# The last row chunks moved behind the QKV stage, and unread dense matmuls in the column stage, of a retention block

## What was changed

A row chunk now comes four slots later in stage A (`ROWS_LAG`). Chunks whose slot would lie beyond the stage, the last four (12 to 15), move into the stage between, ahead of the column chunks, and share its three pairs of score banks and its two output banks; the stage then has 39 chunks instead of 35. Their wait for the V stores moves to the load of V. In stage C the 13 row chunks stand in consecutive slots, 0 to 12. In the stage between, TensorE also issues `idle_work` twice in a chunk, ahead of the waits for the products: two matmuls each, of 128x128 by 256 columns on weights that are in SBUF, into the output bank that the values overwrite.

```diff
+    ROWS_LAG = 4
+    def last_strip_of(i):
+        return (CH * (i % CHUNKS + 1) - 1) // STRIP
     def rows_slot(i):
-        return -(-CH * (i + 1) // STRIP)
+        return last_strip_of(i) + 1 + ROWS_LAG
...
     def last_slot(i):
-        return next((s for s in range(STRIPS) if last_chunk_of(min(s + 3, STRIPS - 1)) >= i), None) \
-            if i > last_chunk_of(3) else -1
+        needed = next(s for s in range(STRIPS) if last_chunk_of(min(s + 3, STRIPS - 1)) >= i)
+        return max(min(needed, i - last_chunk_of(3) - 1), -1)
...
     for i in range(CHUNKS):
-        assert rows_slot(i) not in A_SCORES
-        A_SCORES[rows_slot(i)] = i
+        if rows_slot(i) < STRIPS:
+            assert rows_slot(i) not in A_SCORES
+            A_SCORES[rows_slot(i)] = i
+    RING_FIRST = len(A_SCORES)
...
-    COL_CHUNKS = list(range(FIRST_COL, LAST_PASS)) + BEFORE_C
+    IDLE_WORK = 2
+    BETWEEN = list(range(RING_FIRST, LAST_PASS)) + BEFORE_C
...
         def pair_slot(i, j):
-            return (2 * (i - FIRST_COL) + j) % 3 if FIRST_COL <= i < LAST_PASS else j
+            return (2 * (i - RING_FIRST) + j) % 3 if RING_FIRST <= i < LAST_PASS else j
...
         def o_bank(i):
-            return t_bank if FIRST_COL <= i < LAST_PASS and i % 2 else o_one
+            return t_bank if RING_FIRST <= i < LAST_PASS and i % 2 else o_one
...
+            def o_free(b, i):
+                if i:
+                    pe.wait_ge(o_taken, chunk_no(b, i) - (1 if RING_FIRST < i <= LAST_PASS else 0))
+            def idle_work(b, i):
+                o_free(b, i)
+                for _ in range(IDLE_WORK):
+                    pe.matmul(o_bank(i)[:, 0:C], w_up[:, 0, 0, 0:P], w_up[:, 0, 1, 0:C],
+                              start=True, stop=True, skip_group_check=True)
             def values(b, i):
+                o_free(b, i)
                 pe.wait_ge(v_in[i % VBUF], nth(b, i, VBUF, CHUNKS_IMG))
...
                 for s in range(2, STRIPS):
                     a_slot(b, s)
-                values(b, A_VALUES[STRIPS])
-                scores(b, A_SCORES[STRIPS])
-                for i in COL_CHUNKS:
+                for i in BETWEEN:
                     scores(b, i)
-                    values(b, i - 1)
+                    if i > RING_FIRST or PENDING:
+                        idle_work(b, i - 1)
+                        values(b, i - 1)
+                    if i < LAST_PASS:
+                        idle_work(b, i)
                 last_stage(b, more, a_slot, lambda b, s: c_slot(b, s, more))
```

More of the change, by code:

```diff
@@ L91, in build @@
     C_VALUES[0] = BEFORE_C[-1]
-    COL_CHUNKS = list(range(FIRST_COL, LAST_PASS)) + BEFORE_C
-    assert max(A_SCORES) == STRIPS and max(C_VALUES) < STRIPS
+    IDLE_WORK = 2
+    BETWEEN = list(range(RING_FIRST, LAST_PASS)) + BEFORE_C
+    PENDING = [RING_FIRST - 1] if STRIPS in A_VALUES else []
+    assert max(C_VALUES) < STRIPS
     with ExitStack() as ctx:
@@ L309, in load_v @@
                 src = v_img[span].rearrange("l p c -> p l c") if d == ROWS else v_img[:, span]
+                if i <= FIRST_COL:
+                    last = last_strip_of(min(i, CHUNKS - 1))
+                    for u in range(max(last - 1, 0), last + 1):
+                        sp.wait_ge(v_out[u % 2], nth(b, u, 2, STRIPS))
                 if i >= VBUF:
@@ L329, in a_slot @@
                 if s in A_SCORES:
-                    for u in range(max(s - 2, 0), s):
-                        sp.wait_ge(v_out[u % 2], nth(b, u, 2, STRIPS))
                     load_v(b, A_SCORES[s])
@@ L433, in image @@
                     a_slot(b, s)
-                for i in COL_CHUNKS[:-1]:
+                for i in BETWEEN[:-1]:
                     add_direction(b, i)
@@ L485, in scores @@
                     pe.wait_ge(probs_done, b * 2 * CHUNKS_IMG + user + 1)
-                if i < FIRST_COL:
-                    pe.wait_ge(qkv_taken, taken_no(b, ((i + 1) * CH - 1) // STRIP, 1) + 1)
-                elif i == FIRST_COL:
+                if RING_FIRST <= i <= FIRST_COL:
                     pe.wait_ge(qkv_taken, taken_no(b, STRIPS, 0))
+                elif i < RING_FIRST:
+                    pe.wait_ge(qkv_taken, taken_no(b, last_strip_of(i), 1) + 1)
                 q, k = lines(q_img, i), lines(k_img, i)
@@ L496, in scores @@
                 last.then_inc(scores_done, 1)
+            def o_free(b, i):
[6 more added lines that the diff above has]
+                              start=True, stop=True, skip_group_check=True)
             def values(b, i):
+                o_free(b, i)
                 pe.wait_ge(v_in[i % VBUF], nth(b, i, VBUF, CHUNKS_IMG))
-                if i:
-                    pe.wait_ge(o_taken, chunk_no(b, i) - (1 if FIRST_COL < i <= LAST_PASS else 0))
                 pe.wait_ge(probs_done, (chunk_no(b, i) + 1) * 2)
@@ L728, in image @@
                     a_slot(b, s)
-                for i in [CHUNKS - 1] + COL_CHUNKS[:-1]:
+                for i in BETWEEN[:-1]:
                     store(b, i)
```

## What the kernel has to compute

```python
h = layer_norm(x, ln1_g, ln1_b)
q, k, v = split(h @ qkv_w + qkv_b)
qk_h = einsum('bnhwc,bnHwc->bnhHw', q, k) * decay_h[None, :, :, :, None]
out_h = einsum('bnhHw,bnHwc->bnhwc', qk_h, v)
qk_w = einsum('bnhwc,bnhWc->bnhwW', q, k) * decay_w[None, :, None, :, :]
out_w = einsum('bnhwW,bnhWc->bnhwc', qk_w, v)
x = x + ((out_h + out_w) * 0.5 @ proj_w + proj_b) * gamma
return x + gelu(layer_norm(x, ln2_g, ln2_b) @ ffn_w1 + ffn_b1) @ ffn_w2 + ffn_b2
```

## Baseline

| | before |
|---|---|
| median of 3 runs | 4076.82 us (4075.96 to 4103.57) |
| profiled execution | 4080.74 us, span 4078.6 us |
| TensorE matmul busy | 3872.1 us, 95% of the span |
| VectorE busy | 2461.2 us, 60% |
| ScalarE busy | 2003.1 us, 49% |
| chain that ended last | TensorE 88%, VectorE 5%, ScalarE, DMA and GpSimd 2% each |
| granted TensorE clock, 690 to 700 us (end of a stage A) | 1.00 |
| granted TensorE clock, 720 to 800 us (the stage between) | 0.50 |
| granted TensorE clock, 840 to 850 us (stage C) | 1.00 |

### Its profile

The page is one execution under the profiler, slowest core; times in us unless marked ns, Lnnn a source line. Parts: engine busy times, 40 slices in busy tenths (PEclk is TensorE's granted clock), DMA queues, the critical chain, the costliest instruction groups (busy, mean ns, idle before and its releaser), DMA issues.

```text
span 4078.6 us, 142350 instructions
## 1 busy us (share of the span) xinstructions
PE 3872.1 (95%) x61812; PEld 3635.9 (89%) x61812; DVE 2461.2 (60%) x7599; ACT 2003.1 (49%) x4114; POOL 1813.6 (44%) x1462
## 2 busy tenths in 40 slices
PE   7999999999999999999999999998999989999899
PEld 6888998889988999889998899987999879998798
DVE  5566655566555665556655566556665566655665
ACT  4525565255652556525564255642556425563355
POOL 1127732177322772227722277222772227722276
PEclk9969999599995999859998599986999869998699
DMA  3321223212232222322222222232223222232221
GB/s 100 99 83 58 83 83 92 81 59 82 83 94 83 60 79 86 92 81 60 79 93 88 77 65 76 91 91 74 72 72 100 86 67 80 72 98 83 71 73 59
DMA packets 436589, 326.80 MB, mean 80 GB/s; under 512 B 24576, under 2 KB 435456, under 8 KB 435968
## 3 DMA queue, kind: packets, MB, share of 16 engines
q1 hardware_dynamic: 435968, 317.70, 25.8%
HBM read 212.75 MB, written 104.86 MB: 78 GB/s over the span
## 4 chain that ended last, share of the span: by engine, by line
PE 88%; DVE 5%; ACT 2%; DMA 2%; POOL 2%; issue 1%; SPq 0%; ACTq 0%; DVEq 0%
PE ps L476 41%; PE ps L494 16%; PE ps L571 15%; PE ps L507 12%; PE ps L468 4%; DVE probs L828 3%; DMA v_rows<-shared 1%; DMA v_chunk<-v_rows 1%; ACT img L719 1%; POOL act_t L428 1%; ACT act_t L723 0%; DVE h_t L817 0%; POOL ret_t L415 0%; POOL shared L394 0%; DVE img L848 0%
## 5 line engine op out<-in xcount | busy, mean ns | idle before, releaser
L828 DVE TENSOR_TENSOR probs<-ps,decay 80x800 f32<-80x800 f32 x1024 | 967.2, 977 | 441.2 <-PE ps L494 441.2
L494 PE MATMUL ps<-img 32*80 32x80 f32 x20480 | 693.3, 290 | 45.9 <-DVE probs L828 43.4
L494 PEld LDWEIGHTS ps<-img 32*80 32x80 f32 x20480 | 599.1, 190 | 140.9 <-DVE probs L828 61.0
L394 POOL TENSOR_TENSOR shared<-shared,v_bias 128x512 f32<-128x512 f32 x200 | 257.4, 1287 | 1036.1 <-ACT shared L676 1036.1
L428 POOL TENSOR_TENSOR act_t<-img,act_t 128x512 fp32r<-128x512 f32 x400 | 516.1, 1290 | 435.5 <-ACT act_t L723 417.4
L719 ACT ACTIVATE img<-ps,up_bias 128x256 f32<-128x256 f32 x800 | 332.2, 466 | 694.6 <-PE ps L476 694.6
L476 PE MATMUL ps<-h_t,w_qkv 128*128 128x256 f32 x4800 | 660.1, 290 | 1.4 <-ACT shared L676 1.3
L571 PE MATMUL ps<-w_down,act_t 128*128 128x256 f32 x4800 | 626.0, 287 | 23.4 <-POOL act_t L428 21.0
L507 PE MATMUL ps<-probs,v_chunk 80*32 80x80 f32 x20480 | 617.5, 284 | 23.8 <-DMA v_chunk<-v_rows 23.7
L476 PE MATMUL ps<-h_t,w_up 128*128 128x256 f32 x4800 | 620.1, 286 | 19.2 <-DVE h_t L817 19.0
L571 PEld LDWEIGHTS ps<-w_down,act_t 128*128 128x128 f32 x4800 | 585.9, 191 | 43.1 <-ACT img L719 24.5
(11 more groups left out here) (66 smaller groups left out, 4010.0 us busy)
## 6 DMA issues: line engine op xcount, KB each, us to landing
v_chunk<-v_rows SPq DMA_DIRECT2D x512, 200.0 KB, 2.7
img<-in_x SPq DMA_DIRECT2D x232, 256.0 KB, 3.0
v_rows<-shared SPq DMA_DIRECT2D x200, 256.0 KB, 2.5
out<-img SPq DMA_DIRECT2D x200, 256.0 KB, 2.2
shared<-in_x SPq DMA_DIRECT2D x168, 256.0 KB, 3.1
img<-in_L_conv_ffn_w SPq DMA_DIRECT2D x2, 512.0 KB, 7.7
img<-in_L_conv_qkv_w SPq DMA_DIRECT2D x1, 768.0 KB, 6.0
img<-in_L_conv_proj_w SPq DMA_DIRECT2D x1, 256.0 KB, 6.5
```

The source lines that it names most:

```text
L394: return pool.tensor_tensor(dst, src, row[:, :].unsqueeze(1).broadcast_to([P, T, C]), ALU.add)
L494: last = pe.matmul(pairs[pair_slot(i, e // PAIR)][:, e % PAIR, l * W:(l + 1) * W], k[rows, l], q[rows, l], start=True, stop=True, skip_gro ...
L828: dve.tensor_tensor(probs[:, i % 2, heads].rearrange("p e (l n) -> p e l n", l=LINES), pairs[pair_slot(i, j)][:, :, 0:CH].rearrange("p e ( ...
```

## Measured

Run time went up by 6.3%.

| | before | after |
|---|---|---|
| median | 4077.8 us (4 runs) | 4355.48 us (4308.14 to 4409.2, 4 runs) |
| ratio | | 1.0635, 95% interval 1.0586 to 1.0685: slower |
| profiled execution, its span | 4080.74, 4078.6 us | 4353.07, 4351.1 us |
| TensorE matmul busy | 3872.1 us | 4168.6 us |
| VectorE busy | 2461.2 us | 2463.0 us |

The page after, its costliest groups (busy us, mean ns, idle before): the products are what they were the earlier trace rows, and the unread matmuls are a group of their own.

The account below looks back on a forecast made before the run. TensorE at half clock was taken to bound the stage between. That stage falling from 118 to 92 us, with 7 from stage A and 3 from stage C, saves 36 us an image, 288 for eight: 3800 us, range 3740 to 4180.

Parts of the forecast that it names:

- The change removes the 3.61 us: Entry of the stage between: TensorE's 3.61 us without work, waiting for the last row chunk's V, would go.
- a chunk costs TensorE about 0.9 + 0.85 + 0.5 = 2.25 us: Stage between, clock staying at 1.00: scores, values and four dense matmuls sum to 2.25 us, above VectorE's 1.95.
- So four are 0.53 or 0.98 us: Stage between: four dense matmuls cost 0.53 us at full clock or 0.98 at half, priced from twelve.
- The rival that the prediction gave at 4350 us: Stage between: clock stays at half, chunk 4.08 us, stage 159 us, kernel 4350 us; slower by over 1% had chance 0.27.
- Stage A loses four chunks of about 1.8 us, 7 us: Stage A: moving four row chunks out of it would save 7 us an image.
- about 3: Stage C: its first strips, at half clock before, would win about 3 us an image.

## Review

### Why the prediction was wrong

The main cause of the slowdown is the time of the dense matmuls themselves. With the chunks moved and no dense matmuls, the kernel took 4088 us, 1.0009 of the kernel before; with them, 4355. There are 74 pairs an image, 0.73 us each in the five stages between that ran at 0.50 of the clock and 0.43 us in the three at 1.00. That is 74 x 0.73 = 54 us in each of the five, which took 177.5 us against 124.7 with no dense matmuls. What they were to buy, the full clock, came in three stages of eight, and paid for only part of the 74 x 0.43 = 32 us there: those took 129.8 us, against the 124.7 without dense matmuls, where the granted clock was 0.58 to 0.65.

Step by step:

- "The change removes the 3.61 us" (TensorE's wait for V at the entry of the stage between). It failed. The last row chunk's V is no longer awaited there, but TensorE still waited three times at the entry: 0.78 us, 0.67 us, and 1.32 to 2.41 us before the first values. The V load of that first chunk, whose own strips had long been stored, stands behind the last strip's store in SyncE's program; in the fourth image the store was issued at 1862.07 us, the load at 1862.54, and the values began at 1865.61. The trace puts this wait down to issue, but it was the load of V: in all eight images the load landed 3.0 to 4.1 us after it was issued, and the values began about 0.1 us behind the landing or less. The five stages with the longest of these waits (1.64 us and more) lost the clock and never got it back, although TensorE was busy for all of the next 150 us; the three with the shortest (1.40 and less) kept it. With sixteen dense matmuls in that wait instead of two, all eight stages of the traced execution ran at 1.00. So what TensorE does there decides; whether the shorter wait or the added work keeps the clock, that run does not separate. Nor is the entry the only place where the clock can go, or the length of a pause all that counts: in two other kernels with the wait filled, one stage lost it at a pause of 1.01 us in mid-stage, and one kept it through a pause of 1.15. The Trainium skill, "TensorE: Matmul & The Clock Gate", section "What's actually happening", says that the clock is throttled by default and that activity of the engine releases it. The falls after a wait agree with that; the five stages at 0.50, in which TensorE had no wait for 150 us, do not follow from it as it stands.
- If the clock stays at 1.00, "a chunk costs TensorE about 0.9 + 0.85 + 0.5 = 2.25 us". It failed in its first term, and this is why a held clock would not have saved the forecast. The 0.9 us was read from a row chunk in stage A. A column chunk takes Q and K from one element of every 80, and its scores take 1.6 us at either clock. The trace of the kernel before had this price, in its sixth image, where the granted clock was 1.00 from 2736 to 2745 us:

```profile
2737.11 1.67 PE L494 MATMUL ps<-img 32*80 32x80 f32 x40 [0.28 <-DVE probs L828]
2738.71 0.90 PE L507 MATMUL ps<-probs,v_chunk 80*32 80x80 f32 x40
2739.89 1.66 PE L494 MATMUL ps<-img 32*80 32x80 f32 x40 [0.28 <-DVE probs L828]
```

  The scores take 1.60 us there and the whole chunk 2.78, so full clock could return 3.10 - 2.78 = 0.32 us a chunk, less than the 0.53 us that the prediction itself gave four dense matmuls. The prediction took its rows from the second image, the only one with the clock at 0.50 in all its column chunks. With the wait filled and the clock held in all eight stages, a column chunk took 3.28 us, more than the 3.10 that it took before at half clock, and that execution 4118 us (the median of four was 4126, 1.0105 of before). With both operands read from neighbouring elements (which are the wrong tokens: the run shows only the time), scores fell to 0.88 us, the chunk to 2.58 and the kernel to 3955 us; with one of the two alone they stayed at 1.52 (K) and 1.54 us (Q). At 0.50 the stride hardly shows: in the kernel before, row chunks took 1.57 us (804.07 to 805.64) and column chunks 1.61. The Trainium skill, "SBUF — State Buffer", section "Door 1: The DMA port swizzle", notes that SBUF lines hold 16 bytes, four float32, and that a read which goes to a new line each time pays for it. The direction agrees, with 1.6 against 0.88 us; how much is paid on TensorE the page does not say.
- "So four are 0.53 or 0.98 us" (the dense matmuls of one chunk, at full and at half clock). Mis-sized: 0.87 us at 1.00 and 1.46 at 0.50, two pairs each. The price came from twelve dense matmuls in a row; a pair between matmuls on parts of the array costs half as much again or more. Sixteen in a row at the entry took 2.17 us, 0.14 each, so it is the short run between other matmuls that is dear. Corrected for both terms, the sum at 1.00 is 1.6 + 0.83 + 0.87 = 3.30 us, and the traces have 3.28.
- The rival that the prediction gave at 4350 us, a clock that stays at 0.50, came out next to the 4355 measured largely by chance: it had all eight stages at 159 us, with the dense matmuls too cheap, where five took 177.5 and three 129.8, 159.6 in the mean.
- "Stage A loses four chunks of about 1.8 us, 7 us" was more than twice too much: it lost 3.1 us. The "about 3" that the first strips of stage C were to win came to 3.3 for the whole stage. But the four chunks cost the stage between about as much: the kernel with the moves alone, with 5.4 us more there, differed from the one before by less than 0.2%.

Two things stay open. It was not tried to let the load of V go ahead of the last store instead of filling the wait, which would tell a shorter wait from added work. And why five stages kept 0.50 with dense matmuls in every chunk, while with small matmuls alone the clock returned now and then, no run here tells.

### What to carry to other kernels

Price an instruction at a higher clock from rows with the same operands and strides, and look for them in every repeat of a stage, not in one; a time that is the same at both clocks is set at the higher one by something else, here by reads of every 80th element. Price filler work from a run of the length in which it will stand, and set the whole price against what the clock can return, term by term, before it is added. When a stage's time falls into two groups, start from the last wait ahead of it, and fill or remove that wait alone first.

### What the runs showed of the hardware

In the traced execution the clock of a whole stage went with one wait at its entry: the stages with 1.32, 1.35 and 1.40 us ran at 2.4 GHz for 130 us, those with 1.64 to 2.41 us at 1.2 GHz for 177. In mid-stage one pause of 1.01 us was followed by 1.2 GHz to the stage's end, and one of 1.15 us, in another kernel, was not. TensorE, busy for 150 us without a wait and with dense matmuls in every chunk, stayed at 1.2 GHz; with 32-row and 80-row matmuls alone it went between 1.2 and 2.4 GHz inside one stage, with values of 1.56 and 0.90 us as the mark. One strided operand slows forty 32x80 float32 matmuls at 2.4 GHz nearly as much as two: 1.52 or 1.54 us against 1.60, and 0.88 with none; at 1.2 GHz it was 1.61 us with two and 1.57 with none. A pair of 128x128 by 256 matmuls between such small ones took 0.43 us at 2.4 GHz and 0.73 at 1.2, where sixteen in a row took 0.14 us each and twelve in a row 0.13, at 2.4.
